# Groups of four even steps in a pairwise-interaction tower, with a new order of work

### What is the reference?

```
e = stack([tbl_f[ids[:, f]] for f in range(32)], axis=1)       # 2048 x 32 x 64
z = sum(e, axis=-1)                                            # 2048 x 32
outer = einsum('bpd,pde,bpe->bp', e[:, II, :], kernels, e[:, JJ, :])   # 2048 x 496
h = concatenate([z, outer, dense_ctx], axis=1)                 # 2048 x 544
h = maximum(h @ W_top1 + b_top1, 0)                            # 512
h = maximum(h @ W_top2 + b_top2, 0)                            # 256
y = h @ W_top3                                                 # 2048 x 1
```

### What was edited?

- GROUP goes from 2 to 4: `reduce` sums four even steps in one go, so a part has 8 groups instead of 16.
- The order is another one: which turned step stands behind which even step, in the first part and the later ones; where the transposes, layers and copies stand; which 12 turned steps VectorE sums, and behind which even steps it does so; in the first part, ahead of which even step each transpose stands.
- ScalarE sums a turned step in two pieces of 8 rows, 2 and 4 steps later, instead of four pieces of 4 rows, 3, 3, 4 and 4 steps later. What waits for these sums waits for the number of the last piece in ScalarE's own order (SUMMED), instead of four for each turned step.

```diff
-BY_VECTOR = [_i in (1, 5, 6, 10, 12, 16, 18, 21, 23, 26, 28, 30) for _i in range(NT)]
+BY_VECTOR = [_i in (1, 5, 7, 11, 13, 16, 18, 20, 22, 25, 28, 31) for _i in range(NT)]
...
-GROUP = 2
+GROUP = 4
...
-TURNED_FIRST = [3, 3, 5, 7, 7, 7, 9, 10, 11, 12, 15, 16, 17, 18, 18, 19, 19, 19, 19, 21, 21, 22, 24, 25, 25, 26,
-                27, 28, 29, 29, 31, 31]
-TURNED_LATER = [0, 1, 3, 5, 5, 7, 8, 8, 9, 11, 11, 11, 12, 12, 14, 14, 15, 16, 16, 17, 17, 20, 21, 22, 22, 24, 24,
-                26, 28, 28, 29, 29]
+TURNED_FIRST = [2, 2, 4, 4, 8, 10, 10, 12, 12, 13, 15, 15, 17, 17, 19, 20, 20, 21, 22, 23, 23, 24, 24, 25, 26, 26,
+                26, 27, 28, 29, 29, 30]
+TURNED_LATER = [0, 1, 3, 4, 6, 7, 8, 8, 9, 10, 11, 11, 12, 13, 17, 17, 18, 19, 19, 20, 20, 21, 21, 22, 22, 23, 23,
+                24, 24, 26, 27, 30]
...
-KEEP_Z_LATER = 0
+FIRST_AHEAD = (0, 0, 0, 1, 1, 1, 2, 5, 6, 8, 11, 12, 17, 19, 22, 25)
+KEEP_Z_LATER = 4
...
-    AHEAD.setdefault((0, max(0, FIRST[_a] - 1)), []).append(("x", 0, _a))
+    AHEAD.setdefault((0, FIRST_AHEAD[_a]), []).append(("x", 0, _a))
...
-SUM_BEHIND = (3, 3, 4, 4)
+SUM_BEHIND = (2, 4)
...
+SUMMED = {}
+for _n, (_q, _i, _) in enumerate(e for _s in range(NQ * NS + max(SUM_BEHIND)) for e in sums_due(_s)):
+    SUMMED[_q, _i] = _n + 1
...
-VECTOR_SUMS_BEHIND = (1, 3, 5, 6, 7, 8, 9, 12, 13, 16, 17, 22, 25, 31)
+VECTOR_SUMS_BEHIND = (7, 10, 11, 12, 13, 15, 17, 18, 19, 23, 24, 25, 26, 27, 28, 29, 30, 31)
...
-                        dve.wait_ge(summed_act, len(SUM_BEHIND) * (r - BA + 1))
+                        dve.wait_ge(summed_act, SUMMED[OF_SCALAR[r - BA]])
```

More of the change, by code:

```diff
@@ L125 @@
 PLACED = (
[L126 to L130, removed]
-    ("x", 10, BEHIND, 11, 1),
[L132 to L142, removed]
-)
-KEEP_Z_LATER = 0
+    ("x", 0, BEHIND, -9, 1),
+    ("x", 2, AHEAD, -2, -2),
+    ("x", 4, BEHIND, -1, -1),
+    ("x", 6, BEHIND, 3, -1),
+    ("x", 8, BEHIND, 7, -1),
+    ("x", 10, BEHIND, 11, 1),
+    ("x", 12, BEHIND, 15, -2),
+    ("x", 14, AHEAD, 18, -1),
+    ("xsum", 0, AHEAD, 9, -2),
+    ("t", 0, AHEAD, 6, -1),
+    ("h1", 0, AHEAD, 10, 0),
+    ("h1", 1, AHEAD, 13, -2),
+    ("h1", 2, BEHIND, 19, 2),
+    ("h1", 3, AHEAD, 21, 1),
+    ("h2", 0, AHEAD, 22, 3),
+    ("h2", 1, AHEAD, 25, 0),
+    ("y", 0, BEHIND, 27, 1),
+)
+FIRST_AHEAD = (0, 0, 0, 1, 1, 1, 2, 5, 6, 8, 11, 12, 17, 19, 22, 25)
+KEEP_Z_LATER = 4
 KEPT_LATER = {(_what, _n): _later for _what, _n, _, _, _later in PLACED}
 for _a in range(STAGES):
-    AHEAD.setdefault((0, max(0, FIRST[_a] - 1)), []).append(("x", 0, _a))
+    AHEAD.setdefault((0, FIRST_AHEAD[_a]), []).append(("x", 0, _a))
 for _q in range(1, NQ + 1):
@@ L158, with sums_due @@
 PLACE = {e: n for n, e in enumerate(ORDER)}
-SUM_BEHIND = (3, 3, 4, 4)
+SUM_BEHIND = (2, 4)
 PIECE = 4 * COLS // len(SUM_BEHIND)
+OF_SCALAR = [(_q, _n) for _q in range(NQ) for _kind, _n in STEPS[_q] if _kind == "turned" and not BY_VECTOR[_n]]
+def sums_due(step):
+    due = []
+    for piece in reversed(range(len(SUM_BEHIND))):
+        q, at = divmod(step - SUM_BEHIND[piece], NS)
+        if 0 <= q < NQ and STEPS[q][at][0] == "turned" and not BY_VECTOR[STEPS[q][at][1]]:
+            due.append((q, STEPS[q][at][1], piece))
+    return due
+SUMMED = {}
+for _n, (_q, _i, _) in enumerate(e for _s in range(NQ * NS + max(SUM_BEHIND)) for e in sums_due(_s)):
+    SUMMED[_q, _i] = _n + 1
 KEEPS = {}
@@ L411, in sum_turned @@
                 last.then_inc(summed_act, 1)
[L413 to L417, removed]
             act.wait_ge(small_loaded, 48)
@@ L422, in _ @@
                     keep(*what)
-                sums_due(step)
+                for what in sums_due(step):
+                    sum_turned(*what)
             for n in range(H1 // P):
@@ L562, in sums_of_turned @@
             def sums_of_turned(q):
-                pe.wait_ge(summed_act, len(SUM_BEHIND) * (q + 1) * NTA)
+                pe.wait_ge(summed_act, max(SUMMED[q, i] for i in range(NT) if not BY_VECTOR[i]))
                 pe.wait_ge(summed_dve, (q + 1) * NTD)
@@ L577, in sums_of_block @@
                 last_of_block = TURNED_OF_BLOCK * (b + 1) * TILES
-                pe.wait_ge(summed_act, len(SUM_BEHIND) * (q * NTA + sum(not v for v in BY_VECTOR[:last_of_block])))
+                pe.wait_ge(summed_act, max(SUMMED[q, i] for i in range(last_of_block) if not BY_VECTOR[i]))
                 pe.wait_ge(summed_dve, q * NTD + sum(BY_VECTOR[:last_of_block]))
```

### What does the profiler show before the change?

One profiled execution on the slowest core, in us unless ns is written; L12 is line 12 of the kernel. 1 busy time (PEld: TensorE's weight loads), 2 busy tenths in 40 slices (PEclk: granted clock), 3 DMA queues, 4 the chain that ended last, 5 costly groups with the idle time before them and its releaser, 6 DMA issues.

```text
span 814.7 us, 20371 instructions
## 1 busy us (share of the span) xinstructions
PE 768.5 (94%) x6000; PEld 451.0 (55%) x6000; DVE 722.7 (89%) x684; ACT 682.0 (84%) x5282; POOL 607.1 (75%) x966
## 2 busy tenths in 40 slices
PE   0389989999999999999999999999999999999998
PEld 0245445565655655565556556555565656565556
DVE  0269999989999899989999899999999899998992
ACT  1049897899879997899888998799978998889983
POOL 6776888888888887888868887888868888682000
PEclk9889999999999999999999999999999999999999
DMA  4545111111111111111111111111111111110000
GB/s 135 162 148 166 27 26 24 26 24 26 25 27 25 24 26 21 27 25 24 26 20 24 26 23 23 25 24 26 24 21 25 25 25 26 20 25 8 1 2 1
DMA packets 20014, 28.74 MB, mean 35 GB/s; under 512 B 9024, under 2 KB 9664, under 8 KB 19008
## 3 DMA queue, kind: packets, MB, share of 16 engines
q0 software_dynamic: 16384, 16.81, 10.7%
q1 hardware_dynamic: 3520, 10.63, 3.9%
HBM read 27.40 MB, written 0.01 MB: 34 GB/s over the span
## 4 chain that ended last, share of the span: by engine, by line
PE 79%; POOL 8%; DMA 6%; issue 3%; DVE 2%; ACT 1%; DVEq 0%; POOLq 0%
PE m_ps L649 24%; PE m_ps L633 24%; PE acc L663 13%; PE tr L572 8%; POOL gathered L310 7%; DMA gathered<-in_tbl,idx 6%; PE tr L553 4%; PE tr L586 3%; PE m_ps L572 1%; DVE prod L475 1%; POOL x_half L293 1%; ACT turned_act L409 1%; PE m_ps L635 1%; DVE turned_act L500 1%; PE tr L567 0%
## 5 line engine op out<-in xcount | busy, mean ns | idle before, releaser
L409 ACT ACTIVATE turned_act<-turned_act 128x64 f32<-128x64 f32 x2560 | 611.9, 244 | 2.7 <-DVE turned_act L500 2.6
L310 POOL DMA_INDIRECT gathered<-in_tbl,idx x512 | 489.4, 956 | 101.1 <-issue 76.6
L409 ACT ACTIVATION_READ_ACCUMULATOR turned_act<-turned_act 128x1 f32 x2560 | 488.3, 191 | 0.0
L475 DVE TENSOR_TENSOR prod<-m_ps,x_t 128x1024 f32<-128x1024 f32 x256 | 307.5, 1214 | 21.2 <-PE m_ps L635 20.3
L633 PE MATMUL m_ps<-x_t,k_sb 64*128 64x256 f32 x1024 | 269.1, 389 | 4.2 <-DVE turned_dve L500 2.6
L635 PE MATMUL m_ps<-x_t,k_sb 64*128 64x256 f32 x1024 | 269.4, 390 | 0.0
L649 PE MATMUL m_ps<-k_sb,x_t 64*128 64x512 f32 x1024 | 257.1, 609 | 1.3 <-DVE turned_dve L500 0.7
L633 PEld LDWEIGHTS m_ps<-x_t,k_sb 64*128 64x128 f32 x1024 | 184.4, 188 | 112.4 <-issue 73.7
L500 DVE TENSOR_TENSOR turned_act<-m_ps,gathered 128x1024 f32<-128x1024 f32 x160 | 192.5, 1215 | 13.9 <-PE m_ps L649 6.0
L635 PEld LDWEIGHTS m_ps<-x_t,k_sb 64*128 64x128 f32 x1024 | 184.2, 188 | 0.0
L293 POOL TENSOR_TENSOR x_half<-gathered 128x32 f32<-128x32 f32 x448 | 117.1, 262 | 30.0 <-DVE z_nat L459 20.8
(11 more groups left out here) (36 smaller groups left out, 152.8 us busy)
## 6 DMA issues: line engine op xcount, KB each, us to landing
gathered<-in_tbl,idx POOLq DMA_INDIRECT x512, 2.5
k_sb<-in_kmat SPq DMA_DIRECT2D x7, 1024.0 KB, 4.9
w_sb<-in_w SPq DMA_DIRECT2D x1, 1280.0 KB, 9.0
k_sb<-in_kmat SPq DMA_DIRECT2D x2, 256.0 KB, 3.2
k_sb<-in_kmat SPq DMA_DIRECT2D x1, 512.0 KB, 5.0
w_sb<-in_w SPq DMA_DIRECT2D x1, 512.0 KB, 10.9
idx<-in_ids SPq DMA_DIRECT2D x1, 256.0 KB, 2.7
z_sb<-in_dense_t SPq DMA_DIRECT2D x8, 16.0 KB, 1.8
```

The costliest lines, as they stand in the source:

```text
L310: nc.gpsimd.indirect_dma_start(out=gathered[:, t, G % GR, f * D:(f + 1) * D], out_offset=None, in_=tables[2 * (STAGES - 1 - a) + f], in_of ...
L409: last = nc.scalar.activation(row, row, ACT.Copy, accum_out=z_turned[:, q % 2, t, 16 * c + n:16 * c + n + 1])
L475: nc.vector.tensor_tensor(prod[:, r % PR, :, :].rearrange("p u (e n) -> p u e n", e=2), m_ps[:, p % MR, :, :].rearrange("p u (e n) -> p u ...
```

### What were the times without the change?

| | before |
|---|---|
| time, median of 3 (lowest to highest) | 815.76 us (815.51 to 815.84) |
| profiled execution: its own time, span | 816.48 us, 814.7 us |
| TensorE (PE) busy | 768.5 us, 94% of the span |
| VectorE (DVE) busy | 722.7 us, 89% |
| ScalarE (ACT) busy | 682.0 us, 84% |
| GpSimd (POOL) busy | 607.1 us, 75% |
| mean granted TensorE clock | 0.992 |
| chain of work that ended last | PE 79%, POOL 8%, DMA 6%, issue 3%, DVE 2%, ACT 1% |

### What was predicted before the run?

Outside the start TensorE was taken to bound the kernel: 815.8 us, less 12 for fewer switches into and out of sums, plus 3 for stalls and 0.9 at the end, gave about 807.5 us, range 800 to 815.

### Faster or slower?

Change in run time: -0.39%.

| | before | changed |
|---|---|---|
| time, median of 22 runs each | 815.91 us | 812.55 us |
| lowest to highest | 815.28 to 818.15 us | 810.2 to 816.06 us |
| profiled execution: its own time, span | 816.48, 814.7 us | 812.35, 810.5 us |

The ratio is 0.9961, with a 95% interval of 0.9949 to 0.9973: faster by 0.39%, some 3 us where 8 were forecast.

A forecast was written before the change was run, and what follows sets the result against it.

The forecast's parts named there:

- TensorE bounds the kernel outside the start: From 300 to 400 us TensorE is busy throughout, VectorE for 94.79 us; time falls by what TensorE saves, until VectorE stops it.
- Each group of sums that goes spares a flat 0.22 us, 1.8 us a part: On TensorE, 0.09 us going in plus 0.13 coming out; 64 fewer groups spare 14 us, 12 in the seven later parts.
- About 3 us come back as stalls: Between longer bursts TensorE outruns VectorE and meets three full PSUM buffers more often; VectorE has less idle time: 3 us.
- The start moves by a microsecond either way, and the second part gains like the later ones: First part's saving of about 1.8 us mostly lost in gather waits, start perhaps 1 us either way; seven later parts save 12.
- The tail: At the end the last group is four even steps instead of two, about 0.9 us more behind the last product.
- The strongest way to the other side: Longer bursts starve VectorE, full buffers stop TensorE 0.3 us in each of 64 groups: about 822 us; slower by over 0.2%: 0.16.

### Why was the prediction right in direction and wrong in size?

The kernel became faster because TensorE changes between its three ways of using the array (64-row steps, 32-column sums, whole-array transposes and layers) 42 times in a part instead of 52, which took each later part from 94.6 to 93.6 us. It became faster by only 3.4 us, 815.91 to 812.55, because the new order of the first part gives some 3 us of that away: with the old order put back in that part alone the kernel took 808.68 us, where the kernel before took 814.78 beside it.

- **TensorE bounds the kernel outside the start: right.** TensorE is busy for all of the 100 us from 300 to 400 before and after, and every microsecond saved there less its stalls shows in the length of a part.
- **Each group of sums that goes spares a flat 0.22 us, 1.8 us a part: wrong in form, too high.** A group that stands alone between steps costs 0.35 us, but one that touches a transpose or a layer only 0.14, since that neighbour pays for a change of its own when the group is gone. 14 of the 16 groups of a part stood so before, and all 8 do now. Two lone groups less and six touching ones less give 2 x 0.35 + 6 x 0.14 = 1.5 us a part, and the price of all changes, read from the traces, fell from 8.9 to 7.4. With groups of two in the new order the price was 2.3 us a part more than with four, and with groups of one 5.4 more than with two, where this rule says 2.4 and 5.5 and the flat price 1.8 and 3.5. The Trainium skill, in the page "TensorEngine Tiling (Array Packing)", section "Key Properties", says that changing the tiling mode drains TensorE; by that rule it is changes of mode that have to be counted, not groups, and the traces agree that each costs time: about 0.1 us ahead of a change into the sums, 0.14 in them, and 0.1 in the first step behind, or 8.9 us for 52 changes and 15.1 for 88.
- **About 3 us come back as stalls, because the three PSUM buffers are full more often: right.** The stalls, the time that TensorE stands still beyond the price of its changes, rose from 0.6 to 1.0 us a part, 0.4 where seven parts at 3 us in all make 0.43. In the fourth part of the changed kernel the three largest (0.37, 0.24 and 0.24 us) each end 0.05 to 0.15 us after VectorE has ended an operation that reads a buffer. The 3 us were put down without a sum, so that the size fits is luck. So a part was forecast to gain 1.3 us net and gained 1.0.
- **The start moves by a microsecond either way, and the second part gains like the later ones: this step failed most.** The forecast for the first two parts together was -1.3 us; the profiles show +1.0, with the first part ending 4.5 us later and the second making 3.5 good. In the new order of the first part the transpose of stage 11 (a stage is one of the 16 pairs of embeddings) stands two even steps earlier, and TensorE, which works in order, stood still 3.05 us for its gather at 69 us while work that didn't need it lay behind; VectorE ran dry for 1.52 and 1.23 us, and from 75 to 135 us, where it is busy for 59.87 of the 60 us, it had no time to make that up. With that one transpose two even steps later the kernel took 809.79 us, and the third part started at 228.5 us instead of 231.3, by the forecast 229.0: between these two profiled executions the one place makes 2.8 us, more than the 2.3 by which the step was off. By all runs it is worth 1.3 us (against the changed kernel's runs at the same mean clock of 1.000, median 811.07) to 2.8 us (against all of its runs, by the ratios). I had read the waits for gathers of before (34.7 us) as a fixed sum and not asked which of them the new places of the transposes would lengthen; they became 37.1, and 33.5 with that transpose later.
- **The tail: 0.9 us forecast, 1.6 measured** (17.3 to 18.9 us).
- **The runs of lower clock: not in the forecast.** Half of the changed kernel's runs had a mean granted clock below 1.000, and all of them were slower than the others; the median of all is 1.5 us above that of the runs at 1.000 (812.55 and 811.07 us). Why the one goes with the other stays open.
- **The strongest way to the other side, that longer bursts starve VectorE and stop TensorE (822 us, by its own terms 815.8 - 12 + 19.2 + 0.9 = 823.9): not in this kernel, but real.** With groups of four alone, in the old order, the kernel took 833.62 us and stalled 3.5 us a part; with VectorE's sums cut to an eighth on top of that 812.52 us and 1.1. The new order of the later parts is what keeps the stalls at 1.0; which piece of it does so was not tried. I named the mechanism and then judged the grouping as if the order were a detail.

In sum, against the forecast of -8.1 (815.8 - 12 + 3 + 0.9 is 807.7, rounded there to 807.5): first two parts 2.3 us worse, the five parts behind them together 1.4 worse, the last part 0.3 better, the tail 0.7 worse, which leaves the -4.0 of the profiled executions.

### What carries over to other kernels?

Count changes of how the array is used along TensorE's program order, not the groups you merge: taking away a burst that leans on another kind of work saved 0.14 us here, a lone one 0.35. Merging bursts and ordering the work for them are one change: groups of four in the old order cost 19 us here, and the new order with groups of two 17. And in an engine that works in order, as TensorE did in front of that transpose, look at each wait for a transfer in the start-up by itself, and ask what stands behind it that could run first.

### What did the runs show of the hardware?

The changed kernel spreads more than the kernel before: 11 of its 22 runs had a mean granted clock of 1.000 and took 810.2 to 812.4 us, the other 11 had 0.995 to 0.998 and took 812.7 to 816.1. The kernel with the old first part had 0.991 to 0.994 in all its runs and still took 808.5 to 810.5, and before had 0.991 to 0.994 in the 15 runs beside the experiments. In before the clock is down while TensorE mostly waits for gathers; the windows view:

```profile
35.00:45.00 10.00, 2.86 (x12) 1.76 (x12) 0.84 (x2) 0.77 (x2) 7.49 (x8) 0.50 0.46 138
```

The clock is 0.50 there, the 1.2 GHz level, with TensorE 29% busy. It is still low when TensorE has work again:

```profile
45.00:50.00 5.00, 5.00 (x30) 1.71 (x26) 2.02 (x2) 0.00 (x0) 3.59 (x4) 0.67 0.62 223
50.00:55.00 5.00, 5.00 (x47) 3.05 (x46) 5.00 (x6) 4.23 (x33) 3.78 (x5) 1.00 0.16 31
```

In the first of these TensorE is busy throughout at a mean clock of 0.67 and starts 30 matmuls, in the second 47 at 1.00. So the low clock costs TensorE something before too; what that does to the kernel's time no run shows. Where it falls in the longer runs of the changed kernel no trace shows; the median of those 11 runs is 814.7 us against 811.07 for the others, and that these 3.6 us are the clock's is likely and not shown.
